# Two thirds of a shared expert's early work interleaved with the expert tiles, and a bias moved from TensorE to GpSimd

## What was changed

Of layer 0's shared expert only group 0 still follows the attention. Groups 1 and 2 are divided into 24 steps (4 gates, 4 ups, 4 downs each), one in every second round of the expert loop from round 8, in PSUM banks 6 and 7. Group 3 stays behind the loop. Layer 0's last three result buffers leave AS_ for the place of the early shared weights, so group 3's products no longer wait for the result rows. The shared weights' second load is issued ahead of attention 1's weights. The output bias of layer 1 is spread over 128 partitions and added to X by GpSimd, two tiles at a time, after those tiles are normed for the attention's input and before the projection is added.

```diff
@@ -27,7 +27,8 @@
 K0 = 8
 K1 = 7
 NEW = 22
-EARLY = 3
+EARLY, BESIDE = 1, 3
+STEP0 = 8
 NBX = 7
 NYT = 6
 BIG = 65536.0
@@ -89,6 +90,16 @@
 FIRST_A = ORDER.index(T1)
 
 
+def beside(i, late):
+
+
+    m, odd = divmod(i - late - STEP0, 2)
+    if odd or not 0 <= m < 12 * (BESIDE - EARLY):
+        return None, 0
+    g, m = EARLY + m // 12, m % 12
+    return (("gate", "up")[m % 2], 4 * g + m // 2) if m < 8 else ("down", 4 * g + m - 8)
+
+
 class Once:
 
 
@@ -256,6 +267,7 @@
         late = lo + 768 * (NEW - 13)
         BXS = [BX[:, i, :] for i in range(4)] + [R[:, NR - ROW * i:NR - ROW * i + ROW] for i in (3, 2, 1)]
         YTS = [YT[:, i, :] for i in range(3)] + [AS_[:, 3, 0:D], AS_[:, 3, D:2 * D], AS_[:, 2, D:2 * D]]
+        YTS0 = YTS[0:3] + [R[:, NR - 3 * ROW - D * i:NR - 3 * ROW - D * (i - 1)] for i in (3, 2, 1)]
         SG0L = R[:, late:late + 2048].rearrange("p (c n) -> p c n", c=2)
         SD0L = R[:, late + 2048:late + 3072].rearrange("p (c n) -> p c n", c=4)
         W1 = R[:, 0:24576].rearrange("p (e n) -> p e n", e=R1)
@@ -487,9 +499,6 @@
                     pairs = [(CXT[:, k, c, :], wo[:, c, :]) for c in range(2)]
                     w.wait_ge("d_cx", 16 * l + n + 1)
                     w.wait_ge(f"l_{WNAMES[4 * l + 3]}", 48)
-                    if l:
-                        w.wait_ge("l_small", 128)
-                        pairs.append((ones[0:1, :], BO[0:1, :]))
                     mm(e, bank("wo", n, sem="d_x", n=16 * l + n + 1), pairs).then_inc(S["s_wo"], 1)
                     yield from pause(11)
                     w.wait_ge("d_hr", 16 * l + n + 1)
@@ -618,9 +627,35 @@
             w.wait_ge("d_add", 4 * EARLY)
             w.wait_ge("d_lg", 16)
             w.wait_ge("d_ps", 16)
+            def shared_step(what, k):
+
+                if what == "down":
+                    g, j = k // 4, k % 4
+                    w.wait_ge("d_as", 4 * g + 4)
+                    if j > 1:
+                        w.wait_ge("d_add", k - 1)
+                    mm(e, PS[:, 6 + j % 2, 0:256],
+                       [(AS_[:, i, j * P:j * P + P], SD0L[:, i, :]) for i in range(4)]).then_inc(S["s_dn"], 1)
+                    return
+                g, i = k // 4, k % 4
+                rhs = [H2T[:, c, g * 512:g * 512 + 512] for c in range(2)]
+                w.wait_ge("l_s0", 64)
+                w.wait_ge("d_add", 4 * g)
+                if what == "gate":
+                    w.wait_ge("a_ss", k)
+                    mm(e, PS[:, 6, :], [(SG0L[:, c, i * P:i * P + P], rhs[c]) for c in range(2)])
+                else:
+                    w.wait_ge("d_as", k)
+                    mm(e, PS[:, 7, :], [(SG0L[:, c, 512 + i * P:512 + i * P + P], rhs[c]) for c in range(2)]).then_inc(
+                        S["s_gu"], 1)
+
+            w.wait_ge("a_h2t", 16)
             for i in range(E0 + 3):
                 if i < E0:
                     turn_rows(i)
+                what, k = beside(i, 0)
+                if what:
+                    shared_step(what, k)
                 if 0 <= i - 1 < E0:
                     j = i - 1
                     s = j % NEW
@@ -645,7 +680,7 @@
             w.wait_ge("a_yt", E0)
             for _ in shared(0, 4, lambda c, i: SG0L[:, c, i * P:i * P + P],
                             lambda c, i: SG0L[:, c, 512 + i * P:512 + i * P + P], lambda i: SD0L[:, i, :],
-                            ready0, range(EARLY, 4)):
+                            ready0, range(BESIDE, 4)):
                 pass
             ready1 = set()
             attention(1, [shared(1, 1, lambda c, i: sg1[:, c, :], lambda c, i: su1[:, c, :], lambda i: sd1,
@@ -775,10 +810,10 @@
             w.wait_ge("s_dn", 4 * EARLY)
             for i in range(4, NBX):
                 bx0_load(i)
+            e.dma_start(SG0L, chunks("sgu0")).then_inc(S["l_s0"], 16)
+            e.dma_start(SD0L, chunks("sd0")).then_inc(S["l_s0"], 16)
             for i in range(4, 8):
                 w_load(i)
-            e.dma_start(SG0L, chunks("sgu0")).then_inc(S["l_s0"], 16)
-            e.dma_start(SD0L, chunks("sd0")).then_inc(S["l_s0"], 16)
             for i in range(E0 + 3):
                 if i + NBX < E0:
                     bx0_load(i + NBX)
@@ -918,7 +953,7 @@
                 j = i if i < E0 else i - E0
                 e.indirect_dma_start(
                     out=yb[:, :], out_offset=bass.IndirectOffsetOnAxis(ap=DI[:, j:j + 1].bitcast(U32), axis=0),
-                    in_=YTS[result(i)[0]], in_offset=None, bounds_check=bound, oob_is_err=False).then_inc(
+                    in_=(YTS0 if i < E0 else YTS)[result(i)[0]], in_offset=None, bounds_check=bound, oob_is_err=False).then_inc(
                         S[f"yt{result(i)[0]}"], 16)
 
             w.wait_ge("z_y0", 16 * 16)
@@ -935,13 +970,21 @@
                             w.wait_ge("p_y", py.n)
                             e.tensor_tensor(yl[:, 0:wd], yl[:, 0:wd], yl[:, wd:2 * wd], ALU.add).then_inc(*py.up())
                         w.wait_ge("p_y", py.n)
-                        w.wait_ge("d_add", 16 if n >= 4 * EARLY else 4 * EARLY)
+                        w.wait_ge("d_add", 16 if n >= 4 * BESIDE else 4 * BESIDE)
                         e.tensor_tensor(X[:, n, :], X[:, n, :], yl[:, 0:256], ALU.add).then_inc(S["p_xc"], 1)
                     yield from pause(7)
 
             py = Chain(S["p_y"])
 
-            sweep(1, main, nothing, finish_of(1), y_add(), [])
+            def bias(b):
+
+                yield from pause(24)
+                w.wait_ge("l_small", 128)
+                w.wait_ge("d_h", 16 + 2 * b + 2)
+                xs = X[:, 2 * b:2 * b + 2, :]
+                e.tensor_tensor(xs, xs, BO[:, :].unsqueeze(1).broadcast_to([P, 2, D]), ALU.add).then_inc(S["p_bo"], 1)
+
+            sweep(1, main, bias, finish_of(1), y_add(), [])
             w.wait_ge("d_pad", 1)
             for x in range(16, 32):
                 r = e.value_load(PAD[0:1, x:x + 1], min_val=0, max_val=DUM_A * P)
@@ -1136,7 +1179,7 @@
                     w.wait_ge(f"yt{slot}", 16 * (n - 1))
                 if slot > 2:
                     w.wait_ge("s_dn", 4 * EARLY if i < E0 else 32)
-                e.activation(YTS[slot], PS[:, 4 + j % 2, 0:256], ACT.Copy, scale=WC[:, j % 8:j % 8 + 1]).then_inc(
+                e.activation((YTS0 if i < E0 else YTS)[slot], PS[:, 4 + j % 2, 0:256], ACT.Copy, scale=WC[:, j % 8:j % 8 + 1]).then_inc(
                     S["a_yt"], 1)
 
             for i in range(E0 + 3):
@@ -1146,9 +1189,14 @@
                     if j > 1:
                         w.wait_ge("d_ac", j - 1)
                     e.activation(SL[:, j % 2, :], PS[:, 2 + j % 2, 0:P], ACT.Silu).then_inc(S["a_sl"], 1)
+                what, k = beside(i, 1)
+                if what == "up":
+                    w.wait_ge("s_gu", k + 1)
+                    w.wait_ge("d_as", k - 1)
+                    e.activation(SS_[:, k % 2, :], PS[:, 6, :], ACT.Silu).then_inc(S["a_ss"], 1)
                 if 0 <= i - 3 < E0:
                     yt_out(i - 3)
-            for _ in shared(0, 4, ready0, range(EARLY, 4)):
+            for _ in shared(0, 4, ready0, range(BESIDE, 4)):
                 pass
             e.preload_act_table_set("natural_log_exp_and_others")
             ready1 = set()
@@ -1314,6 +1362,8 @@
                 def finish(n, active):
                     gs = 2 + n % 2
                     yield from pause(5)
+                    if l:
+                        w.wait_ge("p_bo", n // 2 + 1)
                     w.wait_ge("s_wo", 16 * l + n + 1)
                     e.tensor_tensor(X[:, n, :], misc(l, "wo", n), X[:, n, :], ALU.add).then_inc(S["d_x"], 1)
                     yield
@@ -1359,8 +1409,6 @@
                         w.wait_ge("s_gu", (0, 16)[l] + k + 1)
                         if nchunk * (g - (2 if nchunk == 1 else 0)) + i >= 4 or l:
                             w.wait_ge("s_dn", max(0, 16 * l + (4 * g if nchunk == 4 else 4 * (g - 3))))
-                        if l == 0 and k >= 4 * EARLY and z > 1:
-                            all_back(w, E0 - 1)
                         e.tensor_tensor(AS_[:, z, :], SS_[:, ws, :], PS[:, 2 * ws + 1, :], ALU.mult).then_inc(S["d_as"], 1)
                         k += 1
                         yield from pause(3)
@@ -1479,6 +1527,15 @@
                     if j > 2:
                         w.wait_ge("s_y", j - 2)
                     e.tensor_tensor(AC[:, j % 3, :], SL[:, j % 2, :], PS[:, 2 + j % 2, P:2 * P], ALU.mult).then_inc(S["d_ac"], 1)
+                what, k = beside(i, 1)
+                if what == "up":
+                    w.wait_ge("a_ss", k + 1)
+                    w.wait_ge("s_gu", k + 1)
+                    w.wait_ge("s_dn", 4 * (k // 4))
+                    e.tensor_tensor(AS_[:, k % 4, :], SS_[:, k % 2, :], PS[:, 7, :], ALU.mult).then_inc(S["d_as"], 1)
+                elif what == "down":
+                    w.wait_ge("s_dn", k + 1)
+                    add0(k, 6 + k % 2)
 
```

(10 more changed lines are left out.)

## The computation

```python
# x: (8, 256, 256) f32, so T = 2048 tokens of D = 256; ctx: (8, 120, 256)
x = x + xattn0(layernorm(x), ctx, mask)          # 16 heads of 16
x = x + ffn0(layernorm(x))
x = x + xattn1(layernorm(x), ctx)                # with b_q, b_k, b_v, b_o
x = x + ffn1(layernorm(x))                       # 32 experts top 6, 16 anchors, shared expert

def ffn0(h):      # 64 experts, top 8, capacity 128 rows each; I = 128, shared Is = 512
    gu = h @ shared_gate_up_w
    shared = silu(gu[:, :512]) * gu[:, 512:] @ shared_down_w * sigmoid(h @ shared_gate_w)
    w, idx = top_k(softmax(h @ gate_w), 8);  w = w / w.sum(-1)
    # each expert's first 128 (token, k) rows:  y = silu(row @ gate_e) * (row @ up_e) @ down_e
    return shared + sum_over_k(w * y)            # rows over capacity give zero

def xattn1(h, ctx):
    ...
    return Y @ W_o + b_o
```

## Where the time went without the edit

| what | value |
|---|---|
| time, median of 3 (lowest to highest) | 1051.82 us (1047.47 to 1052.33) |
| time of the profiled execution | 1048.58 us |
| its span | 1046.5 us |
| busy: PE / DVE / POOL / ACT | 902.4 / 659.0 / 540.0 / 499.3 us |
| mean granted TensorE clock | 0.905 |
| shared groups 0 to 2 in layer 0 | about 247 to 316 us |
| the 64 expert tiles of layer 0 | about 316 to 421 us |
| shared group 3 | about 421 to 454 us |
| attention 1 | about 455 to 691 us |

### Profiler output for the unedited kernel

How to read it: one execution, slowest core, us unless ns; L and a number is a source line. 1 busy time by engine, 2 the same in 40 slices (tenths; PEclk the granted TensorE clock), 3 DMA queues, 4 the chain that set the end, 5 groups by cost and what they waited for, 6 DMA issues and landing times. The chain is left out here.

```text
span 1046.5 us, 23260 instructions
## 1 busy us (share of the span) xinstructions
PE 902.4 (86%) x6378; PEld 669.6 (64%) x6378; DVE 659.0 (63%) x3257; ACT 499.3 (48%) x1608; POOL 540.0 (52%) x545
## 2 busy tenths in 40 slices
PE   5888888878998999788988989877899999999970
PEld 2666666655557988355666766644687777777740
DVE  2666667664225666337788788855565666666688
ACT  2777666665003444116665565430254555555520
POOL 1005555677303665599435456746455556656630
PEclk9898889889999999898998799767999999999955
DMA  9998511106209996565311122268678645545497
GB/s 324 347 376 277 184 65 59 36 24 223 66 0 341 399 400 213 214 237 196 149 51 73 67 84 95 106 257 341 207 214 255 198 152 152 157 143 151 112 408 247
DMA packets 114448, 198.82 MB, mean 190 GB/s; under 512 B 18840, under 2 KB 86765, under 8 KB 111250
## 3 DMA queue, kind: packets, MB, share of 16 engines
q1 hardware_dynamic: 84786, 139.14, 39.2%
q0 software_dynamic: 23040, 50.38, 13.1%
q10 hardware_dynamic: 6496, 7.83, 2.3%
HBM read 114.01 MB, written 98.98 MB: 204 GB/s over the span
## 5 line engine op out<-in xcount | busy, mean ns | idle before, releaser
L883 POOL DMA_INDIRECT buf<-R,RI x240 | 235.6, 982 | 251.0 <-ACT R L1035 137.9
L675 PE MATMUL PS<-R,XT 128*128 x640 | 154.8, 366 | 5.9 <-DVE XT L1467 5.9
L919 POOL DMA_INDIRECT yb<-YT,DI x99 | 96.5, 974 | 107.5 <-DVE DI L1460 103.4
L300 PE MATMUL PS<-R 128*128 128x256 f32 (+2 forms) x352 | 115.4, 463 | 33.9 <-DMA R<-in_ctxT 10.3
L1467 DVE COPY XT<-PS 128x256 f32<-128x256 f32 x224 | 95.0, 424 | 49.5 <-PE PS L305 46.2
L919 POOL DMA_INDIRECT yb<-AS_,DI x93 | 90.6, 974 | 66.5 <-DVE DI L1460 60.0
L675 PEld LDWEIGHTS PS<-R,XT 128*128 128x128 f32 x640 | 106.5, 196 | 14.0 <-issue 6.8
L300 PEld LDWEIGHTS PS<-R 128*128 128x128 f32 (+1 forms) x352 | 68.5, 212 | 65.5 <-issue 30.2
L691 PE MATMUL PS<-R,AT 128*128 (+1 forms) x320 | 102.8, 405 | 0.0
L1035 ACT ACTIVATE R<-R,MX 128x120 f32<-128x120 f32 x256 | 80.2, 389 | 45.1 <-DVE MX L1296 45.1
L1175 ACT ACTIVATE SL<-PS 128x128 f32<-128x128 f32 (+1 forms) x160 | 42.8, 267 | 111.6 <-PE PS L675 104.8
(11 more groups left out here) (204 smaller groups left out, 1890.9 us busy)
## 6 DMA issues: line engine op xcount, KB each, us to landing
R<-in_ew SPq DMA_DIRECT2D x64, 384.0 KB, 7.8
BX<-buf SPq DMA_DIRECT2D x128, 140.0 KB
yb<-Z SPq DMA_DIRECT2D x16, 1024.0 KB
R<-yb SPq DMA_DIRECT2D x16, 1024.0 KB, 4.7
R<-buf SPq DMA_DIRECT2D x96, 140.0 KB
R<-in_w SPq DMA_DIRECT2D x8, 1536.0 KB, 12.9
R<-yb SPq DMA_DIRECT2D x8, 1536.0 KB, 10.5
buf<-Z SPq DMA_DIRECT2D x8, 1120.0 KB, 14.0
```

What stands on the lines that cost most here:

```text
L300: m = e.matmul(out_, left, right, start=(i == 0), stop=(i == len(pairs) - 1))
L675: x = e.matmul(PS[:, 2 + j % 2, 0:2 * wd], XT[:, j % 3, k, :], src[:, bass.ds(regs[j], 1), k * 2 * wd:(k + 1) * 2 * wd].rearrange("p a n - ...
L883: e.indirect_dma_start(out=(buf1 if l else buf0)[:, :], out_offset=bass.IndirectOffsetOnAxis(ap=RI[:, n % 6, k:k + 1].bitcast(U32), axis=0 ...
L919: e.indirect_dma_start(out=yb[:, :], out_offset=bass.IndirectOffsetOnAxis(ap=DI[:, j:j + 1].bitcast(U32), axis=0), in_=YTS[result(i)[0]], ...
```

## Forecast, written ahead of the run

TensorE was taken to bound the kernel where the change acts, with DMA at its limit beside it. Loop end +3, group 3 -11 and bias matmuls -5 summed to -13 us: 1039 us forecast, range 1028 to 1050.

## On the chip

Run time went up by 0.86%.

The changed kernel takes 1058.73 us (median, 1053.56 to 1065.32) against 1050.19 us before: ratio 1.0086, 95% interval 1.0059 to 1.0113. It is slower by about 9 us. The profiled execution spans 1058.4 us.

What follows compares the result with a forecast made beforehand.

Steps and rivals of the forecast that it cites:

- The moved groups lose no TensorE work: Layer 0's shared expert: two groups moved beside the expert tiles need about 44 us of TensorE in either place.
- the 44 in the sum: Layer 0's expert loop: TensorE time of the two moved groups, about 22 us each.
- The loop then ends about 3 us later: Layer 0's expert loop: ends near 280 + 98 + 44 + 2 = 424, about 3 us later than before.
- the 10 forecast: Ahead of layer 0's expert loop: 10 us of new TensorE idling, as the loop can start only near 280.
- the 6 us of waits in the old loop mostly go: Layer 0's expert loop: some 6 us of waiting mostly vanish, since the added work gives the DMA queues slack.
- Without that wait group 3 takes 22 us in place of 33: After layer 0's loop: group 3's third product no longer waits for all result rows in a shared tile; 11 us less.
- Worth about 5 us: Attention 1: removing layer 1's bias matmuls, 12.7 us of overlapping TensorE time, gains about 5 us.
- have room, though the first waits for layer-normed rows and may hold up the combine: GpSimd: its eight bias additions of 512 columns fit, but the first may delay the combine; no size given.
- the strongest way to a slower kernel: GpSimd, held by first bias additions, delivers combined rows late; late loop start brings low clock: about 1058 us; slower 0.09.

## Looking back

### Why the prediction was wrong: what the kernel waits for after the loop is the combined rows

**The main cause.** The change put GpSimd's first bias addition between its second and its third combined tile, and that addition waits for layer-normed rows. GpSimd runs in program order and stood still for 24.6 us; its last combined tile, which attention 1 needs, came at 546.1 us for 509.8. With only this wait put into the kernel before, adding nothing, the kernel took 1068.14 us for 1051.19 (ratio 1.0155, 1.0054 to 1.0256). With the bias on GpSimd alone it took 1062.74 (ratio 1.0103), with the interleaved steps alone 1049.46 (ratio 1.001, 0.997 to 1.005: no difference shown), and with the same additions 36 places later in GpSimd's program 1046.9 (ratio 0.998). So the place of this one wait accounts for the whole measured loss, within the intervals. The run with the wait alone, whose interval runs from 5.7 to 27 us, shows that the loss is there and sizes it only roughly.

**How late rows cost time.** Two windows of the changed kernel in attention 1 (stretch, length, busy us and count for PE, PEld, DVE, ACT, POOL, then clock, DMA share, GB/s):

```profile
484.00:492.00 8.00, 6.96 (x20) 3.81 (x18) 2.42 (x6) 1.22 (x3) 7.68 (x7) 0.50 0.50 150
524.00:548.00 24.00, 15.71 (x126) 11.57 (x122) 23.60 (x50) 9.37 (x35) 21.93 (x18) 0.69 0.26 94
```

and the same windows of the kernel with the interleaved steps and the bias still a matmul, whose expert loop ended within 0.4 us of it:

```profile
484.00:492.00 8.00, 6.48 (x39) 4.22 (x37) 6.59 (x12) 4.82 (x17) 7.69 (x7) 0.92 0.48 150
524.00:548.00 24.00, 20.94 (x238) 15.62 (x237) 21.09 (x109) 15.40 (x57) 5.91 (x6) 1.00 0.16 64
```

From 484 to 492 the granted clock is 0.50, the lower of its two levels (1.2 GHz), where it had risen to 0.92 with the rows in time; attention 1's third pair of tiles waits there for GpSimd (VectorE idles 5.5 us ahead of the pair's layer-norm statistics, 4.82 of them here):

```profile
490.29 0.43 DVE L1283 BATCH_NORM_STATS2 ST<-X 128x6 f32<-128x256 f32 x1 [4.82 <-POOL X L974]
```

From 524 to 548 VectorE is busy for 23.60 of 24 us with only 50 instructions, for 109 with the interleaved steps alone. Some of them are held by GpSimd's additions to the combined rows, which in the kernel before were over at 510, when one of attention 1's 16 residual adds was done. VectorE's timeline there, and a GpSimd line beside its maximum:

```profile
530.38 1.66 DVE L1584 TENSOR_TENSOR GS<-G 128x4 f32<-128x4 f32 x1
...
536.26 2.29 DVE L1602 SCALAR_TENSOR_TENSOR KEY<-CNTG,T_ 128x32 f32<-128x32 f32 x1
538.48 0.64 DVE L1344 TENSOR_REDUCE MX<-PS 128x4 f32<-128x480 f32 x1
...
541.46 2.45 DVE L1307 TENSOR_SCALAR R<-X,MV,NW 128x256 f32<-128x256 f32 x1
...
538.59 2.06 POOL L971 TENSOR_TENSOR R<-R 128x512 f32<-128x512 f32 x2
```

The multiply-add of 128x32 took 2.29 us; in the kernel before it never takes over 0.193:

```profile
L1545 DVE SCALAR_TENSOR_TENSOR KEY<-CNTG,T_ x16: 191/192/193, 517.9 to 713.3; 128x32 f32<-128x32 f32 x16
```

It began at 536.26 and ended at 538.55, and GpSimd's addition of 1024 columns ran from 536.17 to 538.51. The pair at 541.4 ends together too (543.91 and 543.76). The maximum at 538.48, which reads PSUM, kept its 0.64 us beside GpSimd's next addition. The Trainium skill, "SBUF — State Buffer", section "SBUF: two separate sides", says that the port pair shared by the two engines is an exclusive lock, held for a whole instruction, and that the loser blocks. With that rule the trace agrees: the held instructions end within 0.2 us of GpSimd's.

The last residual add of attention 1 goes with the last combined tile, over the kernel before, the change, and six variants ("beside" is beside the expert tiles):

| kernel | loop's end | last combined tile | last residual add |
|---|---|---|---|
| one group beside, bias a matmul | 418.5 | 507.8 | 691.9 |
| before | 420.6 | 509.8 | 691.6 |
| two groups beside, bias a matmul | 426.9 | 516.1 | 694.2 |
| the change, bias additions 36 places later | 426.0 | 517.5 | 692.1 |
| two groups beside, bias a matmul, group 3's products ahead of VectorE's combined tiles | 431.8 | 527.7 | 711.3 |
| before, with the wait alone | 421.9 | 535.6 | 705.8 |
| before, with the bias on GpSimd | 423.1 | 542.0 | 707.1 |
| the change | 427.3 | 546.1 | 707.2 |

Up to 517.5 it stays near 692 to 694, from 527.7 on it is 706 to 711; the loop's end does not order it so. The row at 527.7 had started its expert tiles 4.0 us late, ahead of anything that its edits touch.

**Point by point.**

- "The moved groups lose no TensorE work": right. A round with one of the 24 steps of the two moved groups took 3.26 us (from 292.33 to 295.59 below), one without 1.55 (to 297.14), so a step costs 1.71 us and 24 steps 41 us, for the 44 in the sum. Over the whole loop TensorE was busy for 43.4 us more (below).
- "The loop then ends about 3 us later": the mechanism was right, the size was not; the loop ended 6.7 us later. The sum had a start at 280, 98 + 44 us of work, and 2 us of waits. From the first gate and up to the last, the kernel before and the changed kernel had:

```profile
315.50:420.60 105.10, 100.03 (x758) 91.88 (x759) 61.79 (x445) 46.43 (x124) 58.36 (x60) 0.98 0.91 337
278.80:427.30 148.50, 143.47 (x886) 118.01 (x887) 68.92 (x460) 49.45 (x132) 58.34 (x60) 0.98 0.75 239
```

  The start came at 278.8, after 8.1 us of idling for the 10 forecast, and the work was 143.5 us. The waits were the term that missed: "the 6 us of waits in the old loop mostly go", but TensorE idled for 5.0 us in the loop, before 5.1. The waits for scattered rows fell from 5.0 to 1.5 us; 3.4 us of new ones stood ahead of the steps, for ScalarE's and VectorE's results. The low clock had no term either: until 285.0 the granted clock was 0.59, and an expert tile's eight matmuls took 2.08 and 1.92 us, later 1.06. That is about 2.5 us (an estimate: 0.41 of 6.2 us), hidden in the busy time.

```profile
277.48 0.45 PE L316 MATMUL PS<-C,BX 128*128 128x128 f32 x1 [8.14 <-DMA BX<-buf]
...
278.76 2.08 PE L312 MATMUL PS<-XT,R 128*128 128x128 f32 x8 [0.18 <-DVE XT L1515]
...
281.05 1.92 PE L312 MATMUL PS<-XT,R 128*128 128x128 f32 x8
...
292.33 0.60 PE L675 MATMUL PS<-R,AC 128*128 128x256 f32 x2
...
295.59 0.60 PE L675 MATMUL PS<-R,AC 128*128 128x256 f32 x2
...
296.24 1.06 PE L312 MATMUL PS<-XT,R 128*128 128x128 f32 x8
297.14 0.60 PE L675 MATMUL PS<-R,AC 128*128 128x256 f32 x2
```

- "Without that wait group 3 takes 22 us in place of 33": wrong. The shared result buffers were blamed for a gap that VectorE's program order makes. It steps the combine in turn with group 3, and its first combined tile waits 10.92 us for the rows from DRAM ahead of the third product (L1412). These rows are loaded only when every result row is back, so this wait ends later than the one that was removed. Freeing the tile AS_, which group 3's products had shared with result rows, left it as it was: 10.95 us before, 10.92 after, and from the loop's last gate and up to group 3's last add 33.6 us before and 33.6 after. The kernel before, then the changed kernel:

```profile
432.43 1.23 DVE L1491 TENSOR_TENSOR R<-R 128x1024 f32<-128x1024 f32 x1 [10.95 <-DMA R<-yb]
...
439.10 1.23 DVE L1548 TENSOR_TENSOR R<-R 128x1024 f32<-128x1024 f32 x1 [10.92 <-DMA R<-yb]
...
441.89 1.28 DVE L1412 TENSOR_TENSOR AS_<-SS_,PS 128x512 f32<-128x512 f32 x2
```

  With two groups beside the tiles, the bias a matmul and group 3's products ahead of VectorE's combined tiles it took 26.1 us, but that kernel was slower than the one before (1064.11 us for 1051.19): its last combined tile came at 527.7 us, for 516.1 without the reordering, and 4.0 of these 11.6 us were there when its expert tiles began.
- "Worth about 5 us" for the bias matmuls: too much, or at least not shown. Between the kernel with two groups beside and the bias a matmul (1049.46) and the same with the bias additions late on GpSimd (1046.9) lie 2.6 us, within the intervals of both.
- GpSimd's additions "have room, though the first waits for layer-normed rows and may hold up the combine": this was the failed step. The wait was seen and named, but no time stood for it in the sum; it held GpSimd for 24.6 us and cost the whole measured loss. It was named again as the strongest way to a slower kernel, at about 1058 us, which is what came. That figure was partly luck: it put part of the cost on the loop's late start and low clock, and these alone made the kernel no slower (1049.46 us for 1050.34). The time could have been had from the program's order and the trace of the kernel before: 24 places in, GpSimd has made two of its 14 tiles, and it starts the last add of the second at 446.55, some 25 us before VectorE norms the first rows:

```profile
446.55 0.73 POOL L939 TENSOR_TENSOR X<-X,R 128x256 f32<-128x256 f32 x1
...
471.15 1.76 DVE L1259 TENSOR_SCALAR R<-X,MV,NW 128x256 f32<-128x256 f32 x2 [0.51 <-ACT NW L967]
```

**What stays open.** With two groups beside the tiles and the bias a matmul the loop ends 6.3 us late and the kernel is no slower. The granted clock in the four windows of 50 us from 500 to 700 was 0.97, 0.86, 0.99, 0.67, and before 0.93, 0.79, 0.99, 0.70, so part of it may be the clock; no run tells this from slack. How much of the late rows' cost is TensorE's low clock and how much VectorE held by GpSimd was not separated either.

### What to carry to other kernels

An operation that moves to another engine takes its wait along, and in an engine that runs in order this wait stands ahead of all that follows: look at what the engine still owes others behind that place, and put the operation behind it. Before an idle stretch is put down to a shared buffer, look for every wait ahead of it in the program of the engine that ends it; here a second one gave the same gap. Work moved beside a loop pays only as far as what it leaves behind still covers the loop's own start: one group beside the tiles gave 0.84%, two gave nothing.

### What the runs showed of the hardware that was not expected

- After 8.1 us without work, TensorE ran the first expert tiles at the lower clock: 0.51 granted over 276 to 284 us, and eight matmuls of 128 columns in 2.08 us for 1.06.
- A GpSimd addition of 1024 columns (2.34 us) stretched a VectorE instruction of 128x32 from 0.19 to 2.29 us, while one that read PSUM kept its time.
